# Causal mask by an affine selection on GpSimd instead of a matmul on TensorE

### What does this kernel compute?

```python
xn = layernorm(x)                                   # x: (2, 4096, 2048)
q  = xn @ w_dq.T @ w_uq.T                           # 16 heads of 128
k, v = split(xn @ w_dkv.T @ w_ukv.T)
attn = einsum('bhqd,bhkd->bhqk', q, k) / sqrt(128)
attn = softmax(attn + triu(-inf, k=1))              # causal mask
out  = einsum('bhqk,bhkd->bhqd', attn, v) @ w_out.T
gate, up = bitlinear(xn, w_gate), bitlinear(xn, w_up)   # 8-bit rows, ternary weights
y = x + out + bitlinear(silu(gate) * up, w_down)
```

### What was edited?

The scores of a masked block are no longer corrected by a second matmul (identity times a tile of 0 and -30000). Instead GpSimd, after the exponential, sets the triangle of the 128x128 block to zero in place, by an affine selection. The masked block of step t is weighed at the end of step t+1, behind a semaphore of GpSimd (mk_p), the other blocks as before. For steps 11 and 13 the masked block is all there is (ALONE), so they have no weighing of their own and are counted one step later. The ring of exponential tiles grows from four to six, each now a tensor of its own. The loads that GpSimd issued ahead, whenever a buffer came free, are now issued in the same program order between the selections. The flag that starts an output bank moves from block 0 to block 1 in steps 0 and 1. The mask's load is gone.

```diff
...
 SWEEP += [(1, k, 0, None) for k in range(10, 20)]
 SWEEP += [(None, k, 0, (k - 20) // 4) for k in range(20, NKC)]
 assert len(SWEEP) == NT
+
+
+OWN_TILE = [slot is None and key // 4 == half for half, key, b0, slot in SWEEP]
+MASK_NO = {t: i + 1 for i, t in enumerate(t for t in range(NT) if OWN_TILE[t])}
+NMASK = len(MASK_NO)
+ALONE = [OWN_TILE[t] and SWEEP[t][2] == 3 and not OWN_TILE[t - 1] for t in range(NT)]
 
 
 def items_of(h):
...
 NU, NV, NS = 18, 80, 36
 NG = 3 * FH - NU - NV - NS
 V_FIRST, S_FIRST, G_FIRST = NU, NU + NV, NU + NV + NS
-V_RING, S_RING = 4, 5
+V_RING, S_RING, PR = 4, 5, 6
 V_AFTER = (1, 2, 4, 5, 7, 8, 10, 11, 13, 14, 15)
 S_AFTER = (5, 11, 17, 23, 29)
 XR = 6
...
     sgb = at("sgb", [128, 2, D], F32, 182)
     kg = at("kg", [128, 2, NK], BF16, 140)
     vg = at("vg", [128, 2, NKC, 130], BF16, 175.5)
-    ptile = at("ptile", [128, 4, 512], BF16, 194)
+    ptile = tuple(at("ptile%d" % i, [128, 512], BF16, kb) for i, kb in enumerate((194, 195, 196, 197, 204, 205)))
     onrm = at("onrm", [128, 8, 128], BF16, 198)
     xqfm = at("xqfm", [128, NQT, FD, 128], F16, 108)
     tsum = at("tsum", [128, 3, 4, 8, 128], F16, 8)
...
         e.wait_ge(qp_mm, 2 * (QCD + FD))
         e.wait_ge(p_u, NU)
         e.wait_ge(xqn_s, NQT)
-        for i in range(2 * NS):
+        def load_s(i):
             b, half = divmod(i, 2)
             if i == S_RING - 1:
                 e.wait_ge(xqs_o[0], 64)
...
                         ).then_inc(s_in[i % S_RING], 16)
             if i in (9, 26, 43):
                 load_kv_weight(1 + i // 17)
+
+        for i in range(S_RING):
+            load_s(i)
+        i = S_RING
+        zero = e.to_reg(0.0)
+        for h in range(HN):
+            for t in range(NT):
+                if OWN_TILE[t]:
+                    n = NT * h + t
+                    q0 = 128 * SWEEP[t][2]
+                    e.wait_ge(ex_s, n + 1)
+                    e.affine_select(out=ptile[n % PR][:, q0:q0 + 128], in_=ptile[n % PR][:, q0:q0 + 128],
+                                    pattern=[[1, 128]], base=0, channel_multiplier=-1, compare_op=ALU.is_ge,
+                                    fill=zero).then_inc(mk_p, 1)
+                if t - 2 in S_AFTER and i < 2 * NS:
+                    load_s(i)
+                    i += 1
         e.wait_ge(pv_mm, NT * HN)
         for j in range(2):
             e.dma_start(out=sgb[:, j, :], in_=scale_blocks[G_FIRST + j]).then_inc(pg_in[j], 16)
...
                 n = NT * h + t
                 q0 = 128 * SWEEP[t][2]
                 e.wait_ge(sc_mm, n + 1)
-                if n >= 4:
-                    e.wait_ge(pv_mm, n - 3)
-                e.activation(out=ptile[:, n % 4, q0:512], in_=banks[3 + n % 3][:, q0:512], func=AF.Exp, scale=SCALE,
+                if n >= PR:
+                    e.wait_ge(pv_mm, n - PR + 1 + OWN_TILE[(t - PR) % NT])
+                e.activation(out=ptile[n % PR][:, q0:512], in_=banks[3 + n % 3][:, q0:512], func=AF.Exp, scale=SCALE,
                              bias=EXPB).then_inc(ex_s, 1)
                 if t in S_AFTER and pk < 2 * NS:
                     abs_half(pk)
...
             elif key // 4 != half:
                 mm = e.matmul(out=bank, lhsT=kt, rhs=qcur[h % 2][:, 512 * half:512 * half + 512], start=True, stop=True)
             else:
-                e.matmul(out=bank[:, q0:512], lhsT=kt, rhs=qcur[h % 2][:, 512 * half + q0:512 * half + 512],
-                         start=True, stop=False)
-                mm = e.matmul(out=bank[:, q0:q0 + 128], lhsT=identb[:], rhs=masksb[:], start=False, stop=True)
+                mm = e.matmul(out=bank[:, q0:512], lhsT=kt, rhs=qcur[h % 2][:, 512 * half + q0:512 * half + 512],
+                              start=True, stop=True)
             mm.then_inc(sc_mm, 1)
 
         def out_block(half, slot, b):
...
             if b < 3:
                 return pp[0].ap()[:, 129 * b:129 * b + 513 + 128][:, bass.ds(qsel[slot], 129)]
             return pp[1].ap()[:, 0:258][:, bass.ds(zsel[slot], 129)]
+
+        def weigh_block(n, b):
+            h, t = divmod(n, NT)
+            half, key, b0, slot = SWEEP[t]
+            return e.matmul(out=out_block(half, slot, b), lhsT=ptile[n % PR][:, 128 * b:128 * b + 128],
+                            rhs=vg[:, h % 2, key, 0:129], start=(t == 0 and b in (1, 3)) or (t == 1 and b == 1),
+                            stop=(t == NT - 1), skip_group_check=True)
 
         def weigh(n):
             h, t = divmod(n, NT)
...
             e.wait_ge(kv_ev, ITEM_NO["v", h, key // 4])
             if n == 0:
                 e.wait_ge(vo_v, 1)
-            for b in range(b0, 4):
-                mm = e.matmul(out=out_block(half, slot, b), lhsT=ptile[:, n % 4, 128 * b:128 * b + 128],
-                              rhs=vg[:, h % 2, key, 0:129], start=(t == 0 and b in (0, 3)) or (t == 1 and b == 0),
-                              stop=(t == NT - 1), skip_group_check=True)
-            mm.then_inc(pv_mm, 1)
+            for b in range(b0 + OWN_TILE[t], 4):
+                mm = weigh_block(n, b)
+            if t >= 1 and OWN_TILE[t - 1]:
+                e.wait_ge(mk_p, NMASK * h + MASK_NO[t - 1])
+                mm = weigh_block(n - 1, SWEEP[t - 1][2])
+            if not ALONE[t]:
+                mm.then_inc(pv_mm, 2 if t >= 1 and ALONE[t - 1] else 1)
 
         def scale_rows():
             e.wait_ge(kv_ev, NITEM - 1)
```

More of the change, by code:

```diff
@@ L34 @@
 EXPB = -5.0
-MASKED = -30000.0
 KB = 1024
@@ L112, in build_nc @@
     xot_d = nc.dram_tensor("xot", [FD, 128, NQ], F32, kind="ExternalInput").ap()
-    masks_d = nc.dram_tensor("masks", [128, 128], BF16, kind="ExternalInput").ap()
     ident_d = nc.dram_tensor("identc", [128, 128], BF16, kind="ExternalInput").ap()
@@ L124, in build_nc @@
     identb = at("identb", [128, 128], BF16, 0)
-    masksb = at("masksb", [128, 128], BF16, 206)
     qcur = tuple(at("qcur%d" % i, [128, NQ], BF16, 0.5 + 2 * i) for i in range(2))
@@ L231, in build_nc @@
     kv_mm, kv_ev = sem("kv_mm"), sem("kv_ev")
-    sc_mm, ex_s, pv_mm = sem("sc_mm"), sem("ex_s"), sem("pv_mm")
+    sc_mm, ex_s, mk_p, pv_mm = sem("sc_mm"), sem("ex_s"), sem("mk_p"), sem("pv_mm")
     rc_v, nr_v, vo_v, t0_v, qc_v = sem("rc_v"), sem("nr_v"), sem("vo_v"), sem("t0_v"), sem("qc_v")
@@ L292, in sync_prog @@
             e.dma_start(out=xrs[it][:], in_=xk_d[it * 128:(it + 1) * 128, :]).then_inc(x_in[it], 16)
-        e.dma_start(out=masksb[:], in_=masks_d).then_inc(c_in, 16)
         e.dma_start(out=cids[0:1, 0:8], in_=cid_d).then_inc(c_in, 16)
@@ L1215, in pe_prog @@
         e.wait_ge(xt_v, 2 * NQT)
-        e.wait_ge(c_in, 32)
+        e.wait_ge(c_in, 16)
         qsel, zsel = [], []
@@ L1536, in _consts @@
 def _consts():
-    masks = np.where(np.arange(128)[None, :] >= np.arange(128)[:, None], 0.0, MASKED).astype(_BF)
-    ident = np.eye(128, dtype=np.float32).astype(_BF)
-    return masks, ident
+    return np.eye(128, dtype=np.float32).astype(_BF)
 def kernel(L0_attn_x, L0_attn_w_dq, L0_attn_w_uq, L0_attn_w_dkv, L0_attn_w_ukv,
@@ L1561 @@
     wdt = np.ascontiguousarray(np.concatenate([wd1, wd2], axis=0))
-    masks, ident = _consts()
+    ident = _consts()
     in_maps = []
@@ L1571 @@
                             xot=np.ascontiguousarray(xo.T).reshape(FD, 128, NQ),
-                            masks=masks, identc=ident,
+                            identc=ident,
                             cidc=np.array([[512 if s < 3 - i0 else 0 for s in range(3)] +
```

### What did one profiled run look like?

The page is one execution under the profiler, slowest core; times in us unless marked ns, Lnnn a source line. Parts: engine busy times, 40 slices in busy tenths (PEclk is TensorE's granted clock), DMA queues, the critical chain, the costliest instruction groups (busy, mean ns, idle before and its releaser), DMA issues.

```text
span 2186.6 us, 43049 instructions; the slowest of 8 cores (2175.8 to 2186.6 us)
## 1 busy us (share of the span) xinstructions
PE 2137.4 (98%) x14044; PEld 1146.2 (52%) x14044; DVE 1395.8 (64%) x1969; ACT 1336.4 (61%) x1657; POOL 131.7 (6%) x248
## 2 busy tenths in 40 slices
PE   5999999999999999999999999999999999999998
PEld 5654546677777775444444444444444434444445
DVE  5973525888888878777777777777766534322221
ACT  4863435777877777777777777777624454422220
POOL 0000000000100000000000000000001000000000
PEclk9999999999999999999999999999999999999999
DMA  9876999989998957998899899989759877955551
GB/s 266 280 217 148 245 258 285 273 288 287 297 295 288 293 201 237 319 309 310 291 315 302 305 302 308 306 299 299 235 153 245 277 270 266 311 213 202 198 210 46
DMA packets 93474, 571.18 MB, mean 261 GB/s; under 512 B 10642, under 2 KB 10898, under 8 KB 35410
## 3 DMA queue, kind: packets, MB, share of 16 engines
q1 hardware_dynamic: 59218, 398.81, 52.9%
q0 software_dynamic: 34048, 169.62, 28.7%
HBM read 547.42 MB, written 48.23 MB: 272 GB/s over the span
## 4 chain that ended last, share of the span: by engine, by line
PE 91%; DMA 4%; DVE 2%; ACT 1%; issue 1%; SPq 0%; DVEq 0%; ACTq 0%
PE pp L1340 35%; PE pp L1489 14%; PE pp L1209 8%; PE pp L1304 6%; PE pp L1254 5%; PE pp L1406 5%; PE pp L1250 5%; PE pp L1170 4%; PE pp L1280 3%; DMA hpair<-hs 2%; PE pp L1278 2%; DMA xr<-xk 1%; PE pp L1500 1%; DVE bst L674 1%; PE pp L1282 1%
## 5 line engine op out<-in xcount | busy, mean ns | idle before, releaser
L576 ACT ACTIVATE ptile<-pp 128x512 bf16<-128x512 f32 x576 | 304.1, 561 | 121.8 <-PE pp L1280 54.7
L1340 PE MATMUL pp<-xqfm,tw 128*128 128x512 f16 x1024 | 241.9, 379 | 0.1
L1340 PE MATMUL pp<-tsum,ws 128*128 128x512 f16 x1024 | 241.9, 379 | 0.0
L1340 PE MATMUL pp<-xqfm,ws 128*128 128x512 f16 x1024 | 231.6, 379 | 0.0
L643 ACT ACTIVATE td2i<-dst,thr 128x2048 int16<-128x2048 f32 x48 | 96.1, 2003 | 207.8 <-PE pp L1489 160.8
L1304 PE MATMUL pp<-vg,ptile 128*128 128x129 bf16 x2112 | 214.4, 220 | 0.5
L741 DVE TENSOR_REDUCE accTw<-svr 128x1 f32<-128x1024 f32 x160 | 193.5, 1209 | 0.0
L1304 PEld LDWEIGHTS pp<-vg,ptile 128*128 128x128 bf16 x2112 | 153.6, 98 | 63.2 <-issue 6.7
L1017 DVE TENSOR_SCALAR td<-td2i 128x2048 bf16<-128x2048 int16 x48 | 33.3, 694 | 216.4 <-ACT td2i L643 216.4
L592 ACT ACTIVATE twi<-gst,thr 128x2048 int16<-128x2048 f32 x63 | 126.1, 2002 | 69.7 <-PE pp L1340 68.9
L1340 PEld LDWEIGHTS pp<-xqfm,ws 128*128 128x128 f16 x1024 | 100.2, 98 | 120.8
(11 more groups left out here) (182 smaller groups left out, 3487.1 us busy)
## 6 DMA issues: line engine op xcount, KB each, us to landing
gst<-wgt SPq DMA_DIRECT2D x64, 1024.0 KB, 7.7
ust<-wut SPq DMA_DIRECT2D x64, 1024.0 KB, 9.8
dst<-wdt SPq DMA_DIRECT2D x64, 1024.0 KB, 5.6
sgb<-wdt POOLq DMA_DIRECT2D x58, 1024.0 KB, 7.8
svr<-wgt SPq DMA_DIRECT2D x46, 1024.0 KB, 12.3
svr<-wut SPq DMA_DIRECT2D x34, 1024.0 KB, 9.3
xr<-xk SPq DMA_DIRECT2D x32, 1024.0 KB, 10.1
ssr<-wut POOLq DMA_DIRECT2D x60, 512.0 KB, 10.6
```

Source lines behind the costliest of these rows:

```text
L576: e.activation(out=ptile[:, n % 4, q0:512], in_=banks[3 + n % 3][:, q0:512], func=AF.Exp, scale=SCALE, bias=EXPB).then_inc(ex_s, 1)
L1340: mm = e.matmul(out=banks[bank_no], lhsT=weights[:, fc, :], rhs=tokens[:, :, fc, :], start=(start and fc == 0), stop=(fc == 7), skip_group ...
```

### What were the times without the change?

| | us |
|---|---|
| median of 3 runs | 2188.06 |
| lowest and highest of them | 2185.91, 2310.68 |
| profiled execution, its own time | 2188.09 |
| its span (slowest of 8 cores) | 2186.6 |
| spans of the eight cores | 2175.8 to 2186.6 |
| TensorE busy | 2137.4 (98%) |
| VectorE busy | 1395.8 (64%) |
| ScalarE busy | 1336.4 (61%) |
| GpSimd busy | 131.7 (6%) |

### Did it help?

The kernel needs nearly the same time, 0.32% more.

| | before | after |
|---|---|---|
| median of 10 runs each | 2185.76 us | 2194.27 us |
| median of the runs in the ratio (9 and 8) | 2185.62 us | 2193.17 us |
| ratio after to before, 95% interval | | 1.0032 [1.0023, 1.0041] |
| span of the profiled execution, slowest core | 2186.6 us | 2189.5 us |
| the attention sweep, mean of the eight cores | 480.5 us | 487.0 us |

The kernel is slower, by 0.32% or 7.0 us by the ratio. The sweep is read from the trace as the time from TensorE's first weight load for scores to its last, on each core.

A forecast was written before the change was run, and what follows sets the result against it. The prediction took TensorE to bound the attention sweep: 2188.1 us, less 7.7 for the mask matmuls, plus about 1 lost in places, gives 2181 us. The range was 2173 to 2192 us, with 95% for within 2%.

The forecast's parts named there:

- TensorE is the limit in the sweep, and it is hardly ever idle: Attention sweep, about 357 to 839 us: TensorE limits, idle 0.5 us before 2112 weighing matmuls, so the gain is TensorE time alone.
- The mask matmuls are worth 128 x 0.06 = 7.7 us: Chain of waits in the sweep: each of 128 mask matmuls holds up 0.06 us, so 7.7 us is the whole possible gain.
- The change adds work on GpSimd, with time in hand, and perhaps 1 us is lost: GpSimd, busy 6%: 128 selections of 0.3 to 0.8 us each fit in about 2 us, sometimes nearer 1; perhaps 1 us lost.
- The sum: Whole kernel: 2188.1 - 7.7 + about 1 = 2181 us, a shorter sweep reaching the end nearly one to one.
- The strongest way to the other side: Masked blocks: a selection takes some 3 us, TensorE waits about 1 us for each of 128; about 2308 us; slower by over 2%: 4%.
- The ring of six gives ScalarE slack that brings no time, and the moved loads cost nothing: Sweep: full TensorE can't turn ScalarE's slack into time; scale-block loads move a step or two, staying four ahead; no term.

### Why was the prediction wrong?

The forecast was 2181 us, at most 2192, so a gain; measured were 2194.27 us, a loss. The main cause of the measured outcome is the new semaphore wait on TensorE, 128 times, not the selection behind it. TensorE's sequencer, the part in whose rows the waits stand, took 0.106 us for each wait in a row of them, although the values had been reached. There were already 3181 of them in an attention sweep of 480.5 us, and among the masked steps it often had no lead over the array, where weight loads and matmuls run. With a wait for a value already reached added to the kernel before in the same 128 steps, its sweep grew by 9.1 us and the kernel took 2193.42 us, where the kernel before took 2184.99 us beside it. With one repeated wait taken out of the changed kernel in these steps, it took 2184.14 us, against 2194.27 us with it.

- *TensorE is the limit in the sweep, and it is hardly ever idle.* Right as to the engine, wrong as to which part of it. The forecast read the idle columns of the matmul groups (0.5 us before 2112 matmuls) as a full array. A matmul is drawn 220 ns long and can follow the last by 56 ns, so these columns hide gaps. The idle time before weight loads for which the profile names no engine, 13.2 us in the sweep before and 28.5 us after on the slowest cores, was the place to look, with the sequencer's wait rows behind it.
- *The mask matmuls are worth 128 x 0.06 = 7.7 us.* The size of this term was off. With these matmuls left out of the kernel before, the sweep was 3.7 us shorter, and the cores' mean span over all comparable runs 2.9 us. Where the next head's first masked scores are made, in long steps, they were worth the full 0.056 us each. In short steps the sequencer set the pace, and the array only waited longer. When TensorE in both kernels no longer waited for values that it had already waited for, the whole change brought 5.3 us.
- *The change adds work on GpSimd, with time in hand, and perhaps 1 us is lost.* The selection was a little shorter than the estimate, 0.29 us against 0.3 to 0.8, and the slack was there: at least 1.78 us lay between a selection's end and its use. With the selections left out but the number of waits kept, the kernel still took 2191.33 us, a ratio of 1.0034 to the kernel before. This is the step that failed: what is added was priced by how long TensorE would be held in a wait, and the wait instruction itself was given no price. It cost 9.1 us of sweep when added by itself.
- *The sum.* It started from 2188.1 us, the profiled execution, where ten runs gave 2185.76 us. In place of -7.7 + 1, the sweep has -3.7 for the matmuls and +9.1 for the waits, 5.4 of the 6.5 us found. By the mean spans of the cores over all comparable runs it is -2.9 and +9.8, or 6.9 us, against the 7.0 us that the ratio gives for the change. A remainder of 1 us is within what executions differ by, so a small share of the selections, up to 1 or 2 us, is neither shown nor ruled out.
- *The strongest way to the other side* was a selection of some 3 us, which would hold TensorE 1 us each time. The kernel did become slower, but by another way: no masked block was held up.
- *The ring of six gives ScalarE slack that brings no time, and the moved loads cost nothing.* This is not shown. With one wait less the changed kernel was level with the one before, though it had as many waits and no mask matmuls, which should have made it about 3 us faster. The ring, the moved loads or the later weighing can have cost that; none was tried alone.

Two things stay open. The changed kernel with one wait less has as many waits as the kernel before and no mask matmuls, yet its sweep, 479.3 us, is 2.5 us longer than that of the kernel before without mask matmuls; where in the step a wait or the masked block stands may matter, which was not tried. And of the 11.3 us that the kernel before gained without its repeated waits, only 2.4 us are in the usual length of the steps; the first and last head (4.7 us) and the single long steps were not followed to their source.

### What carries over to other kernels?

Price every cross-engine handover on the waiting side too: here a wait on TensorE cost 0.07 us in effect and 0.106 us of sequencer time, more than a 128-column matmul at 0.056 us, so moving one small matmul to another engine behind a new wait pays only where the sequencer has room. Count the waits of a stretch against its length before cutting its work: five or six waits are 0.5 to 0.6 us of sequencer time for a step. A single shorter step between long ones did not suffer (0.443 us with and without repeated waits), but several close together did. Leave out waits for values that the same engine has already waited for; here that alone took the changed kernel from 2194.27 to 2167.26 us, and only then did the change itself pay.

### What did the runs show of the hardware?

A wait that is met already is not free on TensorE: its record is 51 ns long, and the next one starts 0.105 us after it at the least, mostly 0.106, in all eight cores and all kernels here. The sequencer can run ahead of the array: in steps 20 to 23 of a head the last wait ahead of a score stands 0.6 to 0.8 us before its weight load (the kernel before, medians), and the steps of 0.874 and 0.889 us have the same length with and without repeated waits. Where the lead is down to 0.08 us, an added wait lengthens the sweep. With 907 waits in place of 3181, the sweep of the kernel before became 11.3 us shorter, of which only 2.4 us show in the medians of the steps. GpSimd's selection on 128x128 bf16 took 0.29 us, against 0.53 us for one of its DMA issues.
